# Exponentials over pairs of score banks: four 512-column banks become two 1024-column pairs

### What is the reference?

```python
def _L0_xattn_ref(q, k, v, Wq, bq, Wk, bk, Wv, bv, Wo, bo):
    qp = (q @ Wq + bq).reshape(b, s, HEADS, DK).transpose(0, 2, 1, 3)   # 16 heads of 8
    kp = k @ Wk + bk                                                     # 1601 x 8
    vp = v @ Wv + bv
    scores = jnp.einsum('bhqd,bkd->bhqk', qp, kp)
    attn = jax.nn.softmax(scores, axis=-1)
    out = jnp.einsum('bhqk,bkd->bhqd', attn, vp)
    out = out.transpose(0, 2, 1, 3).reshape(b, s, d)
    return out @ Wo + bo
```

### What was edited?

ScalarE's exponential takes two neighbouring banks, 1024 columns, in one instruction, so a step has two exponentials instead of four. The ring counts pairs: two slots of two banks instead of four slots of one. A pair is signalled as made after the rest matmul of its odd j, and TensorE waits for a free slot only ahead of the even j. `turn_maxima` and `turn_sums` now take a whole slot of the ring each (in its first bank). The order of TensorE's program within a step is as it was.

```diff
--- before.py
+++ after.py
@@ -44,7 +44,7 @@
 NB = GC // 512
 NQ = GC // P
 PASSES = 2 * B
-RING, SLOTS, QBUFS, PBUFS = 4, 3, 3, 2
+RING, SLOTS, QBUFS, PBUFS = 2, 3, 3, 2
 FULL = S // 512
 REST = S - 512 * FULL
 RESTS_OF = 4
@@ -1144,23 +1144,23 @@
 
             def turn_fill(p):
 
-                return pass_fill(p - 1) + 4 * (TURN_AT + 1) + (p > 1) if p else 0
+                return pass_fill(p - 1) + 2 * (TURN_AT + 1) + (p > 1) if p else 0
 
             def pass_fill(p):
 
-                return 1 + 4 * KT * p + max(p - 1, 0) + min(p, PASSES - 1)
+                return 1 + 2 * KT * p + max(p - 1, 0) + min(p, PASSES - 1)
 
             def score_fill(p, kt, j):
 
-                return pass_fill(p) + 4 * kt + j + (p > 0 and kt > SUMS_AT) + (p + 1 < PASSES and kt > TURN_AT)
+                return pass_fill(p) + 2 * kt + j // 2 + (p > 0 and kt > SUMS_AT) + (p + 1 < PASSES and kt > TURN_AT)
 
             def sums_fill(p):
 
-                return pass_fill(p + 1) + (4 * (SUMS_AT + 1) if p + 1 < PASSES else 0)
+                return pass_fill(p + 1) + (2 * (SUMS_AT + 1) if p + 1 < PASSES else 0)
 
             def fill_bank(n):
 
-                return FILL + n % RING
+                return FILL + 2 * (n % RING)
 
             @block.sync
             def _(sp):
@@ -1286,15 +1286,16 @@
 
                 def exponential(p, kt, j):
                     n = score_fill(p, kt, j)
+                    pair = fill_bank(n)
                     act.wait_ge(fill_made, n + 1)
                     if j == 0:
                         after(act, weighed, p * KT + kt - PBUFS + 1)
-                    nc.scalar.activation(PB[(p * KT + kt) % PBUFS][:, j, :], bank(fill_bank(n)), ACT.Exp).then_inc(fill_taken, 1)
+                    nc.scalar.activation(PB[(p * KT + kt) % PBUFS][:, j:j + 2, :], PS[:, pair:pair + 2, :], ACT.Exp).then_inc(fill_taken, 1)
 
                 save_maxima(0)
                 for p in range(PASSES):
                     for kt in range(KT):
-                        for j in range(NB):
+                        for j in range(0, NB, 2):
                             exponential(p, kt, j)
                         if p and kt == LAG - 1:
                             save_acc(p - 1)
@@ -1463,11 +1464,12 @@
                 def score(p, kt, j):
 
                     n = score_fill(p, kt, j)
-                    after(pe, fill_taken, n - RING + 1)
+                    if j % 2 == 0:
+                        after(pe, fill_taken, n - RING + 1)
                     if kt == 0 and j == 0:
                         after(pe, queries_in[p % QBUFS], QUERIES * (p // QBUFS + 1))
                     rows = slice(HALF * (j % 2), HALF * (j % 2) + QK)
-                    nc.tensor.matmul(bank(fill_bank(n)), KSall[rows, p // 2, kt * P:(kt + 1) * P], QS[p % QBUFS][rows, j // 2 * 512:(j // 2 + 1) * 512],
+                    nc.tensor.matmul(bank(fill_bank(n) + j % 2), KSall[rows, p // 2, kt * P:(kt + 1) * P], QS[p % QBUFS][rows, j // 2 * 512:(j // 2 + 1) * 512],
                                      start=True, stop=False)
 
                 def score_rest(p, kt, j):
@@ -1477,8 +1479,10 @@
                         pe.wait_ge(max_stacked, STACKED * (p + 1))
                         pe.wait_ge(rests_in[p // 2 % 2], RESTS * (p // 4 + 1))
                     rows = slice(HALF * (j % 2), HALF * (j % 2) + HALF)
-                    nc.tensor.matmul(bank(fill_bank(n)), KSR[p // 2 % 2][rows, kt * P:(kt + 1) * P], QR[p % QBUFS][rows, j // 2 * 512:(j // 2 + 1) * 512],
-                                     start=False, stop=True).then_inc(fill_made, 1)
+                    last = nc.tensor.matmul(bank(fill_bank(n) + j % 2), KSR[p // 2 % 2][rows, kt * P:(kt + 1) * P], QR[p % QBUFS][rows, j // 2 * 512:(j // 2 + 1) * 512],
+                                            start=False, stop=True)
+                    if j % 2:
+                        last.then_inc(fill_made, 1)
 
                 def weigh(p, kt):
 
```

### What does the profiler show before the change?

How to read it: one execution, slowest core, us unless ns; L and a number is a source line. 1 busy time by engine, 2 the same in 40 slices (tenths; PEclk the granted TensorE clock), 3 DMA queues, 4 the chain that set the end, 5 groups by cost and what they waited for, 6 DMA issues and landing times. The chain is left out here.

```text
span 895.9 us, 16147 instructions
## 1 busy us (share of the span) xinstructions
PE 795.5 (89%) x5820; PEld 332.0 (37%) x5820; DVE 683.2 (76%) x1337; ACT 571.2 (64%) x1137; POOL 126.4 (14%) x295
## 2 busy tenths in 40 slices
PE   3885799933989999999999999999999999955997
PEld 2553588720123333333333333333333333243454
DVE  4373789664989999999999999999999993053433
ACT  2665355423028888888888888888888889932211
POOL 2076787120000000000000000000000000000000
PEclk9997799956559999999999999999999999985999
DMA  5251000002200000000000000000000000000000
GB/s 172 71 160 35 1 1 0 0 1 53 55 9 1 16 17 2 14 18 1 16 17 2 14 18 2 15 17 5 12 17 10 7 2 2 1 0 1 12 12 23
DMA packets 19909, 18.61 MB, mean 21 GB/s; under 512 B 6904, under 2 KB 16128, under 8 KB 19840
## 3 DMA queue, kind: packets, MB, share of 16 engines
q1 hardware_dynamic: 19840, 17.70, 7.2%
HBM read 14.46 MB, written 2.62 MB: 19 GB/s over the span
## 5 line engine op out<-in xcount | busy, mean ns | idle before, releaser
L1347 DVE TENSOR_REDUCE XS<-PS 128x1 f32<-128x512 f32 (+1 forms) x832 | 498.6, 663 | 36.6 <-PE PS L1442 34.9
L1292 ACT ACTIVATE Z<-PS 128x512 f32<-128x512 f32 x832 | 429.7, 603 | 74.5 <-PE PS L1480 71.9
L1442 PE MATMUL PS<-KSall,SCR 64*128 64x512 bf16 x768 | 269.1, 403 | 13.9 <-DMA SCR<-q_parts 13.3
L1480 PE MATMUL PS<-SCR,XS 64*128 64x512 bf16 x832 | 232.3, 378 | 2.7 <-DMA SCR<-XS 2.7
L1470 PE MATMUL PS<-SCR,KSall 64*128 64x512 bf16 x832 | 234.4, 382 | 0.0
L1489 PE MATMUL PS<-Z,Vall 128*32 128x512 f32 x1664 | 222.0, 605 | 0.6 <-ACT Z L1292 0.6
L1470 PEld LDWEIGHTS PS<-SCR,KSall 64*128 64x128 bf16 x832 | 59.2, 94 | 175.2 <-ACT Z L1292 149.3
L1442 PEld LDWEIGHTS PS<-KSall,SCR 64*128 64x128 bf16 x768 | 59.0, 94 | 104.5 <-DVE XS L1347 69.7
L1480 PEld LDWEIGHTS PS<-SCR,XS 64*128 64x128 bf16 x832 | 62.4, 95 | 50.0 <-DMA SCR<-XS 3.2
L1409 POOL TENSOR_TENSOR ONall<-XS 128x32 f32<-128x32 f32 x64 | 13.3, 238 | 369.2 <-PE PS L1480 328.0
L1489 PEld LDWEIGHTS PS<-Z,Vall 128*32 128x32 f32 x1664 | 32.8, 108 | 50.0 <-ACT Z L1292 40.5
(11 more groups left out here) (218 smaller groups left out, 800.0 us busy)
## 6 DMA issues: line engine op xcount, KB each, us to landing
SCR<-in_ctx SPq DMA_DIRECT2D x8, 768.0 KB
SCR<-q_parts SPq DMA_DIRECT2D x64, 48.0 KB
q_parts<-SCR SPq DMA_DIRECT2D x48, 32.0 KB
X<-in_x SPq DMA_DIRECT2D x2, 512.0 KB, 4.9
SCR<-q_parts SPq DMA_DIRECT2D x32, 32.0 KB
out<-X SPq DMA_DIRECT2D x4, 256.0 KB, 2.3
SCR<-q_parts SPq DMA_DIRECT2D x32, 16.0 KB
SCR<-XS SPq DMA_DIRECT2D x32, 6.0 KB
```

The lines of the kernel that those rows point to most:

```text
L1292: nc.scalar.activation(PB[(p * KT + kt) % PBUFS][:, j, :], bank(fill_bank(n)), ACT.Exp).then_inc(fill_taken, 1)
L1347: nc.vector.tensor_reduce(out, of, axis=AX.X, op=ALU.max, negate=True).then_inc(unit_taken, 1)
L1442: last = nc.tensor.matmul(bank(slot), Q[:, qt * P:(qt + 1) * P], K[:, s * 512:(s + 1) * 512], start=True, stop=True)
L1480: nc.tensor.matmul(bank(fill_bank(n)), KSR[p // 2 % 2][rows, kt * P:(kt + 1) * P], QR[p % QBUFS][rows, j // 2 * 512:(j // 2 + 1) * 512], s ...
```

### How fast was the old version?

| what | value |
| --- | --- |
| median of 3 executions | 896.92 us |
| the profiled execution, its own time | 897.64 us |
| span in the profile | 895.9 us |
| PE (matmul) busy | 795.5 us, 89% |
| DVE (VectorE) busy | 683.2 us, 76% |
| ACT (ScalarE) busy | 571.2 us, 64% |
| reductions of units, L1347, DVE, 128x512, x832 | 498.6 us, 663 ns each |
| matmuls of units, L1442, x768 | 269.1 us, 403 ns each |
| score L1470, x832 / rest L1480, x832 | 382 ns / 378 ns each |
| weigh L1489, x1664 | 222.0 us, 605 ns each |
| window 300 to 400 us: PE / DVE / ACT busy | 100.00 / 95.07 / 84.44 us |
| window 700 to 780 us: PE / DVE / ACT busy | 80.00 / 44.57 / 71.10 us |

### What was expected?

In steps with units (2.50 us) the limit was a loop of TensorE and VectorE, not ScalarE. Terms of +6, +7 and +4 us made +17, less some overlap: 912 us, range 900 to 930; slower by over 0.5% 0.76.

### Did it help?

Change in run time: +1.6%.

The kernel takes 912.06 us after the change (median of 4 executions, 911.68 to 913.59) against 896.96 us before (4 executions beside it, 895.63 to 898.91): a ratio of 1.0156, 95% interval 1.0137 to 1.0175. The profiled execution took 912.38 us, with a span of 910.6 us.

The account below looks back on a forecast made before the run.

Parts of the forecast that it names:

- taken off for overlap: Whole kernel: the terms summed to +17 us, less something that overlaps, giving 912 us.
- ScalarE becomes faster: ScalarE's exponentials in a step: two pairs cover 1.97 us instead of 2.06, time off the path.
- the hand-over in pairs: TensorE and ScalarE: score 2 waits for the previous step's second pair, ahead of rest 1; about 0.15 us late.
- Steps with units: Passes with units: the late score 2 lengthens each step by some 0.03 us, 195 steps, +6 us.
- The turn of the maxima: Transpose takes a whole slot, so score 0 waits for the second pair: +0.45 us in 15 passes, +7 us.
- Steps without units: Last pass, ScalarE the limit: cycle about 2.45 us instead of 2.11, +4 us for 13 steps.
- The other side: Pair's exponential or hand-over 0.1 us shorter: score 2 hardly late, steps stay 2.50 us, about 900 us; no separate chance.

### Why was the prediction right on the time, and which of its terms were off?

The kernel went from 896.96 to 912.06 us because ScalarE and TensorE now hand the score banks over in pairs while TensorE's order stayed made for single banks. The attention stage, which is where the change lies, grew by 15.8 us, and with TensorE's order changed to suit the pairs (rest 1 ahead of score 2, the second unit behind it) 12.7 of them were gone. A score tile j is made by two matmuls, score j and rest j; a step makes tiles 0 to 3.

The forecast was 912 us with a range of 900 to 930. That it came out to 0.1 us is luck: misses of 1 to 2 us cancelled, and 2 us had been taken off for overlap without a term behind it.

- **ScalarE becomes faster: right; that this is off the path holds only for the kernel before.** The pair takes 1021 ns (forecast 1.03 us), and two pairs cover 1.94 us (forecast 1.97) where four exponentials covered 2.06. The Trainium skill (ScalarE: Activation LUTs, What ACT_TABLE_LOAD costs) gives 186 ns + 0.833 ns per column for such an instruction and an overlap of 93 ns between neighbours. An estimate from it is 1039 ns for 1024 columns and 613 for 512; this case's traces show 1021 and 603, and an overlap of 0.10 us between two pairs. Before the change ScalarE waited 0.43 us in each 2.50 us step with units, so there its speed bought nothing. The Trainium skill (Perfetto Trace Analysis, Optimizing Scalar/DVE Operations) says that grouping can improve throughput "if the engine is saturated", and this trace agrees. In the changed kernel the exponentials are part of the loop told next: with the pairs taken by two exponentials of 512 columns each the stage was 15.9 us longer still.
- **The main cause, the hand-over in pairs: right, and shown.** ScalarE may start only when two tiles are made, and TensorE gets two banks back only when both are read; score 2, which needs the second pair of the step before, stands ahead of rest 1, which completes the first pair of this one. That closes a loop through both exponentials: 1.94 us of exponentials, 0.05 until score 2 (forecast 0.07), 0.43 until the next exponential, 2.42 us in the trace. Where steps were shorter than that, they now take 2.42 us: the steps without units (2.145 before) and one step of each pass that has short units (2.21 before). In the 2.50 us steps with full units rest 1 still starts at its old place, 0.66 us into the step, and the loop costs only what a late score 2 pushes back. It is 0.43 us and not more because rest 1, on the other half of the array, starts 0.01 us after score 2 and not behind it. The Trainium skill (TensorEngine Tiling (Array Packing), Key Properties) says that different tiles of the array can load weights and multiply in parallel; this trace agrees with its 0.01 us. With the pairs kept but 512-column exponentials the attention stage took 31.7 us more than before; with the long ones 15.8 more; with the long ones and the new order only 3.1 more, while that order in the kernel before moved the stage by 0.1 (0.6 more in the passes, 0.5 less in the first one, where the clock rose earlier). In the kernel before, the late start alone (an even tile's exponential held until the odd tile is made) cost 2.0 us of the stage and the late release alone (banks given back two at a time) 1.3, and neither lengthened a pass by more than 0.02 us of 33.00: it takes both, and the order.
- **Steps with units, +0.03 us each: right as an average only, and the number of steps too high.** Score 2 came 0.09 to 0.13 us late (forecast about 0.15), and the last unit moved from 1.18 us into the step to between 1.19 and 1.23. Eleven steps of a pass (without that of the turn and that of the sums) grew by 0.30 us, 0.027 each. But they are not alike: seven steps with full units grew by 0.13 us together, less than 0.02 each, and the four around the one with short units by 0.16, a kind of step that the forecast did not know. It also took 195 steps; 11 in each of some 14 passes make about +4 us, not +6.
- **The turn of the maxima, +0.45 us each, +7: a little high.** Score 0 behind the transpose waits for the second pair, as forecast. It is +0.39 us, which makes about 6 us in 15 turns.
- **Steps without units, +4 us for 13 steps: the step of the forecast that failed is their number and length.** The forecast gave them 2.11 us before and 2.45 after, and counted only the last pass. They took 2.145 and take 2.42, and there are 18, as the units run out five steps before the end of the pass before the last (units are made five steps ahead). Even the two steps that the forecast read its 2.11 us from lie there and not in the last pass. The stretch, with the last turn in it, cost +5.0 us.
- **Not foreseen: a part of the first pass.** Up to and with its turn it takes 34.07 us instead of 32.60, +1.5. Of this 0.4 is its turn and some 0.25 its steps, both counted above. Another 0.4 is that an exponential now starts 1.07 us into its step and not 0.64, which is paid once; and about 0.4 came in the first two steps, where score 0 of the second had to wait for the second pair (it starts 5.92 us after score 0 of the first instead of 5.45). TensorE is granted 0.50 of its clock in these two steps, and until when differs from kernel to kernel by up to 2 us, so smaller differences in this pass are not read further.
- **Not foreseen either: +0.6 us ahead of the stage and -1.7 us behind it,** where the change touches nothing. Without the two the measured sum would be some 1.1 us higher.
- **The other side, 900 us if pair and hand-over were 0.1 us shorter,** did not come about: the loop is 0.03 us shorter than forecast. Changing the order gave a like relief: the first exponential then starts at 0.85 us of the step instead of 1.07, and the kernel takes 902.31 us.

### What carries over to other kernels?

Merging instructions over two buffers halves the number of slots and delays both ends of the hand-over: the consumer starts after the second buffer is made, the producer goes on after the second is read. Add up the loop (consumer's work on all slots, signal, producer's work up to the next completed slot) and compare it with each kind of step and not only with the common one: here it was 2.42 us, nearly hidden in steps of 2.50 and in the open in steps of 2.21 and 2.145. If the loop is close, look at the producer's order first: what completes a slot belongs ahead of anything that waits for the next slot, which was worth 12.7 us of the stage here and 9.8 of the kernel (912.06 to 902.31).

### What did the runs show of the hardware that was not expected?

The part of the kernel behind the attention took between 107.0 and 111.4 us in these profiles, though its instructions are the same. Windows of the kernel before in that part (after the engines' busy us: granted clock as a share of 2.4 GHz, DMA share, GB/s):

```profile
809.00:813.00 4.00, 3.40 (x28) 3.31 (x27) 0.53 (x2) 0.19 (x1) 0.00 (x0) 0.81 0.01 4
813.00:817.00 4.00, 0.00 (x0) 0.00 (x0) 3.20 (x12) 1.79 (x3) 0.00 (x0) 0.50 0.00 0
```

and of that kernel with rest 1 moved ahead, whose attention ends at the same time within 0.1 us:

```profile
809.00:813.00 4.00, 4.00 (x21) 4.00 (x20) 0.00 (x0) 0.22 (x1) 0.00 (x0) 0.50 0.02 4
813.00:817.00 4.00, 2.22 (x11) 2.13 (x10) 1.19 (x5) 1.07 (x2) 0.00 (x0) 0.50 0.00 0
```

In the same 4 us TensorE was granted 0.81 of its clock in one and 0.50, its lower level of 1.2 GHz, in the other; 28 matmuls were done in the one and 21 in the other, and the span came out 2.5 us longer (898.4 against 895.9). In both, TensorE had been busy for only a part of the time since the attention's end (5.39 of the first 8 us). Why the clock rose again in one and not in the other was not settled. So a difference of 2 us in the whole kernel says little here about the attention; the length of a pass, the same to 0.01 us in the 13 that are alike, is the better measure. The stage's length is good to about 0.5 us: its first steps ran at 0.50 of the clock too, until 268.8 us of the span in the kernel before and until 267.6 with rest 1 moved ahead.
